# Layer-1 blocks: score order and banks, one low half earlier, a query product moved, routing in pieces

### Which function is being tuned?

```python
# layer-1 attention, for each of the 4 batches
q = rmsnorm((layernorm(x) @ Wq.T).reshape(.., 32, 128), q_norm_w)
k = rmsnorm((ctx @ Wk.T).reshape(.., 8, 128), k_norm_w)      # each group serves 4 heads
v = (ctx @ Wv.T).reshape(.., 8, 128)
scores = einsum('bhqd,bhkd->bhqk', q, k) / sqrt(128) + mask
x = x + einsum('bhqk,bhkd->bhqd', softmax(scores), v).reshape(..) @ Wo.T
# layer-1 feed-forward
h = layernorm(x)
s = sigmoid(h @ gate_w.T) + bias
topk_w, topk_idx = top_k(s, 4);  topk_w /= sum(topk_w) + 1e-20
x = x + sum over the 4 chosen e: topk_w[e] * (silu(h @ Wg[e].T) * (h @ Wu[e].T)) @ Wd[e].T
      + (silu(h @ Sg.T) * (h @ Su.T)) @ Sd.T
```

### What does the change do?

Four things. (1) At the head of a block the second half's last quarter (1,1) of head 0 goes to the ring's banks 4 and 5 (SPARE_HALF), the query product that stood between (0,1) and (1,1) comes after head 1's first quarter, and the first two steps' transposes are made for q = 0 first, each q after its own exponential. (2) VectorE takes the low half of each next head's first step one step ahead, before the row maxima and the additions of the step before it. (3) The query product of step 24 moves to step 21. (4) In the last block GpSimd normalises the six early rows in place of VectorE, the route's chain on VectorE is cut into pieces at five steps, with the gate one step earlier, and two of the six scatters come after the last rows' root. In the expert stage the low halves of the last tile's gate and up weights are taken by VectorE and not by GpSimd.

```diff
+        def half_of(j, q, h):
+            return SPARE_HALF if (j, q, h) == (0, 1, 1) else h
...
-        Q1_STEPS = {24: (1, 0), 25: (1, 1)}
+        Q1_STEPS = {21: (1, 0), 25: (1, 1)}
         Q1_FIRST = [(0, 0), (0, 1)]
...
         FIRST_HALVES = [(0, 0), (1, 0)]
+        SPARE_HALF = 2
...
         ROWS_IN = {t: 3 + t for t in range(EARLY)}
-        ROWS_NORMED = {t: t // 2 for t in range(EARLY)}
-        ROWS_X = {t: 2 + t for t in range(EARLY)}
-        ROOT_READY, LOGITS_AT, CHOICE_AT, PLACES_AT = 9, 9, 11, 14
+        ROWS_X = {t: 1 + t for t in range(EARLY)}
+        ROOT_READY, LOGITS_AT, CHOICE_AT, PLACES_AT = 9, 8, 10, 13
         ROUTE = {"X": ROWS_X, "L": {0: LOGITS_AT}, "N": {0: PLACES_AT}}
         SHARED_HIGHS = {10: 0, 11: 1, 12: 2, 13: 3}
-        SCATTERS_FIRST = 2
+        SCATTERS_FIRST, SCATTERS_ROOT = 2, 4
         XT = (4, 5)
...
         dma_gate, WDKV0 = dma_wdkv, 16
-        dve_xnat = sem("dve_xnat")
+        rows_normed = sem("rows_normed")
         pe_mx = sem("pe_mx")
...
                         root_of_rows(0, EARLY, m + 1)
+                        pool.wait_ge(pool_rstd, B * LN_PER_B + 1)
+                        for t in range(EARLY):
+                            pool.tensor_scalar(xe[:, t, :], xe[:, t, :], mv[:, t, 0:1], rstd[:, t:t + 1], ALU.subtract,
+                                               ALU.mult).then_inc(rows_normed, 1)
                         m += 1
...
                         split_o(1, 0, ld + 64, m + 2, [1])
-                        for t in range(SCATTERS_FIRST, EARLY):
+                        for t in range(SCATTERS_FIRST, SCATTERS_ROOT):
                             scatter(t)
                         root_of_rows(EARLY, TOK, m + 5)
+                        for t in range(SCATTERS_ROOT, EARLY):
+                            scatter(t)
                         number(tile_num, [[1, TILES]], 0, 0)
...
             gu_lows(1, range(4))
-            for j in range(TILES - 1):
+            for j in range(TILES - 2):
                 gu_lows(j + 2, range(4))
...
-                before = n - 1 if plan.order(j) != QUARTERS and n % 2 == 0 else n - 2
-                pe.wait_ge(dve_s, (u0_ + j) * 4 + (before + S0))
+                half = half_of(j, q, h)
+                if half != SPARE_HALF:
+                    before = n - 3 if j == 1 and n <= 2 else 1 if j == 0 and n == 2 else n - 2
+                    pe.wait_ge(dve_s, (u0_ + j) * 4 + (before + S0))
                 for i in range(2):
                     c0, n = CHUNKS[2 * h + i]
-                    dst = ps[:, 2 * h + i, 0:n]
+                    dst = ps[:, 2 * half + i, 0:n]
                     qs = slice(q * P, (q + 1) * P)
...
                     for i in range(min(2, TT - 2 * k)):
-                        t = 2 * k + i
-                        n = keys_in(t)
                         for q in range(QT):
-                            c = i * S + q * P
-                            ins = pe.transpose(ps[0:n, plan.bank(("T", s)), c:c + P],
-                                               probs[:, j % 2, q, t * P:t * P + n], ident)
+                            ins = transpose_p(s, i, q)
                     ins.then_inc(pe_pT, 1)
+                def transpose_p(s, i, q):
+                    j, k = divmod(s, STEPS)
+                    t = 2 * k + i
+                    n = keys_in(t)
+                    c = i * S + q * P
+                    return pe.transpose(ps[0:n, plan.bank(("T", s)), c:c + P],
+                                        probs[:, j % 2, q, t * P:t * P + n], ident)
...
                     scores(0, q, h)
-                    if between and q == 0:
-                        between(-1)
                 for j, i in plan.others(-1, SCORE_AT):
                     scores(j, *QUARTERS[i])
-                for s in range(AHEAD):
-                    transposes(s)
+                    if between and i == 0:
+                        between(-1)
+                pe.wait_ge(dve_s, u0_ * 4 + (4 + S0))
+                for q in range(QT):
+                    pe.wait_ge(act_p, u0_ * QT + q + 1)
+                    for s in range(AHEAD):
+                        if q == 0:
+                            ring_free(("T", s))
+                        for i in range(2):
+                            ins = transpose_p(s, i, q)
+                        if q == QT - 1:
+                            ins.then_inc(pe_pT, 1)
                 for s in range(BLOCK_STEPS):
...
-                pe.wait_ge(dve_xnat, t + 1)
+                pe.wait_ge(rows_normed, t + 1)
                 for k in range(KT):
...
                     exps(0, q)
-                    if between and q == 0:
-                        between(-1)
+                if between:
+                    between(-1)
                 for s in range(BLOCK_STEPS):
...
                 acc = (mx_a if h == 0 else mx)[:, p, q:q + 1]
-                dve.tensor_tensor_reduce(dst, s_half(h, w), mask_sb[:, q, k0_:k0_ + w], 1.0, first, ALU.add, ALU.max,
+                dve.tensor_tensor_reduce(dst, s_half(half_of(j, q, h), w), mask_sb[:, q, k0_:k0_ + w], 1.0, first, ALU.add, ALU.max,
                                          acc).then_inc(dve_s, 1)
...
                 for s in range(BLOCK_STEPS):
-                    lows(*divmod(s, STEPS))
+                    if s == 0 or s % STEPS:
+                        lows(*divmod(s, STEPS))
+                    if s + 1 < BLOCK_STEPS and (s + 1) % STEPS == 0:
+                        lows(*divmod(s + 1, STEPS))
                     for j in plan.heads_done(s):
...
-                    for t in placed(ROWS_NORMED, s):
-                        row_normed(t)
                     if s == CHOICE_AT:
-                        choices(0, EARLY)
+                        best_scores(0, EARLY)
+                    if s == CHOICE_AT + 1:
+                        chosen(0, EARLY)
+                    if s == CHOICE_AT + 2:
+                        by_expert_order(0, EARLY)
                     if s == PLACES_AT + 1:
                         places(0, EARLY, plan.bank(("N", 0)))
+                    if s == PLACES_AT + 2:
+                        place_numbers(0, EARLY)
+                    if s == PLACES_AT + 3:
+                        weights(0, EARLY)
...
-                dve.wait_ge(pool_rstd, B * LN_PER_B + (1 if t < EARLY else 2))
+                dve.wait_ge(pool_rstd, B * LN_PER_B + 2)
                 dve.tensor_scalar(xrow(t), source_row(t), mv[:, t, 0:1], rstd[:, t:t + 1], ALU.subtract,
-                                  ALU.mult).then_inc(dve_xnat, 1)
-            def choices(first, end):
+                                  ALU.mult).then_inc(rows_normed, 1)
+            def best_scores(first, end):
...
+            def chosen(first, end):
+                n = end - first
+                part = slice(first, end)
                 for t in range(first, end):
...
                                                            (E1, TOPK)), AX_X, ALU.add).then_inc(dve_sel, 1)
-                link(B, dve.tensor_reduce(wsum[:, part], best[:, part, 0:TOPK], AX_X, ALU.add))
-                link(B, dve.tensor_scalar(wsum[:, part], wsum[:, part], 1e-20, None, ALU.add))
-                link(B, dve.reciprocal(wsum[:, part], wsum[:, part]))
+            def by_expert_order(first, end):
+                n = end - first
+                part = slice(first, end)
                 dve.wait_ge(dve_sel, 1 if first == 0 else 2)
...
+            def weights(first, end):
+                n = end - first
+                part = slice(first, end)
+                link(B, dve.tensor_reduce(wsum[:, part], best[:, part, 0:TOPK], AX_X, ALU.add))
+                link(B, dve.tensor_scalar(wsum[:, part], wsum[:, part], 1e-20, None, ALU.add))
+                link(B, dve.reciprocal(wsum[:, part], wsum[:, part]))
                 link(B, dve.tensor_tensor(pick_k[:, part], picked[:, part],
...
+            def place_numbers(first, end):
+                n = end - first
+                part = slice(first, end)
                 dve.wait_ge(dve_run, 1 if first == 0 else 2)
...
                 low(xnT_all[1][:, :, cols], xnT_g[t], xnT_all[0][:, :, cols]).then_inc(dve_xlo, 1)
-            choices(EARLY, TOK)
+            best_scores(EARLY, TOK)
+            chosen(EARLY, TOK)
+            by_expert_order(EARLY, TOK)
             product(0)
             places(EARLY, TOK, U)
+            place_numbers(EARLY, TOK)
             product(1)
             tables()
+            weights(EARLY, TOK)
             for n in range(2, 4):
...
+            def last_gu_lows():
+                for i in range(4):
+                    cols = slice(512 * i, 512 * i + 512)
+                    dve.wait_ge(act_whg, 4 * TILES + i + 1)
+                    low(ew[TILES % 2][1][:, cols], gu_raw(TILES, i), ew[TILES % 2][0][:, cols]).then_inc(pool_wl, 1)
...
                 z_low_tile(j, 0)
+                if j == TILES - 2:
+                    last_gu_lows()
```

### Where does the old version spend its time?

One profiled execution on the slowest core, in us unless ns is written; L12 is line 12 of the kernel. 1 busy time (PEld: TensorE's weight loads), 2 busy tenths in 40 slices (PEclk: granted clock), 3 DMA queues, 4 the chain that ended last, 5 costly groups with the idle time before them and its releaser, 6 DMA issues. The chain is left out here.

```text
span 3757.6 us, 76922 instructions
## 1 busy us (share of the span) xinstructions
PE 3584.6 (95%) x24448; PEld 3222.9 (86%) x24448; DVE 2438.8 (65%) x5022; ACT 2161.2 (58%) x5205; POOL 1483.8 (39%) x1940
## 2 busy tenths in 40 slices
PE   7999998899999999999999999999999999988995
PEld 5777775799999999999989999999999999977995
DVE  5666674666666666666666666666666666665555
ACT  4888895455555555555555555555655555544773
POOL 4778797322223232222233222222422222244556
PEclk9999999999999999999999999999999999999998
DMA  9690000210011210100112001001210010125887
GB/s 363 246 325 7 36 1 18 80 34 28 28 32 41 74 40 28 33 28 28 36 51 73 29 28 33 28 28 40 87 33 28 28 33 28 51 90 207 281 281 251
DMA packets 99003, 302.01 MB, mean 80 GB/s; under 512 B 12064, under 2 KB 12064, under 8 KB 98080
## 3 DMA queue, kind: packets, MB, share of 16 engines
q1 hardware_dynamic: 93728, 283.29, 22.3%
q0 software_dynamic: 5120, 16.78, 1.3%
HBM read 233.97 MB, written 100.14 MB: 89 GB/s over the span
## 5 line engine op out<-in xcount | busy, mean ns | idle before, releaser
L1094 PE MATMUL ps<-arena_r 128*128 128x256 f32 (+3 forms) x17364 | 2695.5, 308 | 30.4 <-DVE arena_r L2144 17.1
L1094 PEld LDWEIGHTS ps<-arena_r 128*128 128x128 f32 (+1 forms) x17364 | 2358.0, 188 | 185.6 <-DVE arena_r L2144 25.0
L1743 ACT ACTIVATE arena_r<-ps 128x512 fp32r<-128x512 f32 (+6 forms) x1600 | 732.5, 474 | 672.6 <-PE ps L1437 377.3
L2144 DVE TENSOR_TENSOR arena_r<-ps,arena_r 128x512 fp32r<-128x512 f32 (+4 forms) x1524 | 786.3, 529 | 489.1 <-ACT arena_r L1743 487.3
L2192 DVE CUSTOM_DVE_ANT_0 arena_f<-ps,arena_f 128x801 f32<-128x801 f32 (+1 forms) x512 | 523.1, 1022 | 258.1 <-PE ps L1094 235.8
L840 POOL CAST arena_r<-arena_f 128x512 fp32r<-128x512 f32 x194 | 119.6, 617 | 1108.7 <-PE ps L1094 951.7
L1437 PE MATMUL ps<-arena_f 128*128 128x128 f32 (+1 forms) x3328 | 506.4, 274 | 44.9 <-DVE arena_r L2144 26.4
L1877 ACT ACTIVATE arena_f<-arena_f 128x1601 f32<-128x1601 f32 x256 | 418.0, 1633 | 129.4 <-DVE arena_f L2196 129.2
L1437 PEld LDWEIGHTS ps<-arena_f 128*128 128x128 f32 (+1 forms) x3328 | 379.1, 140 | 65.3 <-DVE arena_r L2144 36.1
L1743 ACT ACTIVATE arena_r<-arena_f 128x512 fp32r<-128x512 f32 (+1 forms) x741 | 383.5, 540 | 53.2 <-DVE arena_f L2696 42.2
L2218 DVE TENSOR_REDUCE arena_f<-ps 128x1 f32<-128x800 f32 (+1 forms) x256 | 252.0, 990 | 156.8 <-PE ps L1174 153.7
(11 more groups left out here) (191 smaller groups left out, 3104.5 us busy)
## 6 DMA issues: line engine op xcount, KB each, us to landing
xs_d<-arena_f SPq DMA_DIRECT2D x33, 1024.0 KB, 13.6
arena_f<-in_wq SPq DMA_DIRECT2D x66, 512.0 KB, 3.6
arena_f<-in_wo SPq DMA_DIRECT2D x64, 512.0 KB, 3.6
spare<-in_ctx_t SPq DMA_DIRECT2D x32, 800.5 KB, 8.0
arena_f<-in_wg SPq DMA_DIRECT2D x32, 512.0 KB, 5.2
arena_f<-in_wd SPq DMA_DIRECT2D x32, 512.0 KB, 3.7
arena_f<-in_wu SPq DMA_DIRECT2D x31, 512.0 KB, 6.1
arena_f<-xs_d SPq DMA_DIRECT2D x31, 512.0 KB, 4.0
```

Source lines behind the costliest of these rows:

```text
L1094: ins = pe.matmul(dst, left[a], right[c], start=start and n == 0, stop=stop and n == len(parts) - 1)
L1743: return act.activation(dst, src, ACT.Copy, **kw)
L2144: return dve.tensor_tensor(dst, src, raw(hi), ALU.subtract)
```

### What were the times without the change?

| what | value |
|---|---|
| time, median of 3 (lowest to highest) | 3757.91 us (3755.43 to 3758.1) |
| time of the profiled execution / its span | 3759.3 us / 3757.6 us |
| TensorE busy / weight loads | 3584.6 us (95%) / 3222.9 us (86%) |
| VectorE / ScalarE / GpSimd busy | 2438.8 us (65%) / 2161.2 us (58%) / 1483.8 us (39%) |
| mean granted TensorE clock | 0.989 of full speed |
| TensorE busy in 80 us within the blocks (1697 to 1777 us) | 78.14 us, clock 1.00 |

### What did the forecast say?

The prediction took TensorE to bound the blocks, busy 78.14 of 80 us. Its terms, 45 us in the blocks, 3 in the last block and 6 at the end, sum to 54 us, so 3704 us; range 3688 to 3730 us.

### Faster or slower?

New time over old: 0.9719, so faster.

The changed kernel takes 3651.82 us (median of 4, 3650.53 to 3653.72) against 3758.01 us: a ratio of 0.9719, with a 95% interval of 0.9702 to 0.9735.

A forecast was written before the change was run, and what follows sets the result against it.

The forecast's parts named there:

- four waits: TensorE's waits in each block: 0.23, 0.57, 0.68 and 0.39 us, 1.87 us in all, or 60 us over 32 blocks.
- the feared slower course: In the blocks, delayed maxima and normalisations on GpSimd make new TensorE waits, 1 us more per block, 3790 us; slower: chance 0.03.
- three quarters of the waits: In the blocks, the share of the 60 us of TensorE waits taken as won: 45 us.
- the transposes' later first group: At a block's head, the first two steps' transposes: their first group was to end about 0.3 us later.
- the delayed maxima: In the blocks, row maxima on VectorE were to be delayed by one low half, 0.65 us.
- the routing in pieces: In the last block, the routing chain cut into pieces, against VectorE low halves held up 1.63 and 2.33 us: about 3 us.
- gathers that begin earlier: At the end, GpSimd freed of the last tile's low halves begins some 5 to 9 us earlier: 6 us won.
- The count of 21 gathers behind the last result: At the end, 21 of the 32 gathers, about 1.27 us apart, start only after the last result has landed.

### Why the gain was twice what was predicted

The main cause: TensorE is full in the 32 attention blocks, and the change removed all four waits that it had in each. A block went from 83.2 to 80.3 us, which is 90 us of the 106 us; in the changed kernel none of the four is left. With all three block parts undone, and the routing and expert changes kept, the kernel took 3746.76 us on a chip where the kernel before took 3762.05 us: 92 us of the gain were gone.

- That TensorE bounds the blocks, and that each part of the change takes away one or two of its waits, was right. Undone singly, the head of the block (bank, query product and transposes) cost 37 us, the early low half 31 us and the query product at step 21 22 us; together they cost 92 us. Nothing was given back elsewhere: the feared slower course, later row maxima that make new waits, did not come.
- The term that was mis-sized is the price of the four waits. The prediction read 1.87 us a block from the idle time ahead of the matmuls, 60 us in all. The same waits leave gaps of 2.79 us in the weight loads, and a block shrank by 2.9 to 3.0 us. A matmul's record overlaps the next one's when they follow closely: a transpose's record is 0.27 us long, and four in a row take 0.60 us, so they start about 0.11 us apart. Before a wait the last one's record runs on by some 0.2 us into what is lost time already. Four waits hide 0.92 us so, and the 1.02 us less of busy time for the same 607 matmuls is about the same amount seen from the other side. The block lengths settle it: the head's two waits have gaps of 1.28 us in the weight loads and 0.80 us of idle time in the matmul rows, and with the head put back alone a block was 1.24 us longer. The Trainium skill, TensorE: Matmul & The Clock Gate, Step-by-step: what each phase is for, states that the drain of one matmul overlaps the start of the next in a stream, and that an isolated one cannot hide it; the trace is in line with it, with 0.20 to 0.24 us for each of these waits. That difference rests on the ends of matmul records, which the profile models; the longer block does not.
- The prediction then took only three quarters of the waits, for the transposes' later first group and for the delayed maxima. All of it came. Three quarters of 60 us is 45 us; 32 times 2.8 us, all of it, is 90 us. So of the 45 us that the blocks gave beyond the forecast, 15 us were this discount and 30 us the price of a wait.
- In the last block the prediction gave the routing in pieces (six of them, each at a step of its own) 3 us. No run shows them. From the last block's mark, its query transposes, to the last rows' statistics the kernel before took 99.5 us and the changed one 96.7 us, but two kernels with the same attention and routing code there took 98.9 us (the last tile's low halves back on GpSimd) and 99.9 us (the root put back), at granted clocks of 0.93 and 0.95 against 0.98. With all three block parts undone and the routing in pieces kept it was 100.9 us. Long waits for low halves stayed: the longest is 2.0 us where it was 2.3 us before the change.
- What was missed is behind the last block: 11.1 us between the last rows' statistics and their normalisation. The prediction put the move of the root (two short GpSimd instructions that the last rows' normalisation needs) ahead of eight scatters at nothing, without a reason. Each row tile has four scatters, so before the change 24 of them stood in GpSimd's queue at 1.27 us each, and TensorE waited 9.8 us for the rows. With the root put back behind all the scatters alone, VectorE's wait for it rose from 1.3 to 8.9 us, and the kernel took 3664.82 us (ratio to the kernel before 0.9742, against 0.9719 for the changed kernel). The other 3.4 us of the 12.3 us that VectorE waited before fit the earlier start of the scatters (76.9 instead of 80.1 us behind the mark), which was not tried alone.
- At the end the prediction gave 6 us to gathers that begin earlier. The tail shrank by 0.9 us. In the kernel before, GpSimd did set the start of the gathers: the first came 0.4 us after its last low half. What the prediction left out is that the gathers also wait for stored result rows, which landed hardly earlier: GpSimd, freed of the low halves, waited 10.4 us for them, and the first gather began 3.8 us after the last tile's transposes instead of 4.6 us. With the low halves given back to GpSimd it still began 3.8 us after them, and the kernel took 3652.9 us, the same. The count of 21 gathers behind the last result was also too high: the last store of result rows was issued at 3722.0 us, and 20 gathers started after that.

Summed: 90.0 us before the last block's mark, 2.8 in it, 11.1 behind it, and 0.8 and 0.9 us in the expert stage and the tail, 105.6 us between the two spans. The first and the third term are shown by undoing their causes, the third in its larger part. The 2.8 and 0.8 us are within what kernels with the same code there differ by. The routing in pieces and the row normalisations on GpSimd were not tried alone; what they are worth stays open, as does the share of each of the three pieces of the head.

### What carries over to other kernels?

Price a wait of a full TensorE by the gap in its weight loads, or by the length of one repeated block, and not by the idle time ahead of the matmul: these short waits cost half as much again (2.79 us against 1.87 us). In a loop that runs 32 times, four waits of half a microsecond were 2.4% of the kernel, and each went away by moving work that was already there. A gain of a few us in one stretch of one trace is to be held against the same stretch of kernels whose code is the same there. Before an engine is relieved, list everything that its next instruction waits for; and look for short instructions on which others wait behind a long queue of DMA issues.

### What did the runs show of the hardware?

In the ordinary blocks the granted clock was 1.00 in both kernels. After the long stall of the last rows it was lower. With the root behind the scatters TensorE was busy 4.49 of 10 us, and for the next 10 us it was granted 0.50 of full speed, the lower of its two levels (1.2 GHz). Windows of 10 us from 3285.7 us:

```profile
3285.70:3295.70 10.00, 4.49 (x20) 3.38 (x18) 1.36 (x4) 1.07 (x2) 7.70 (x10) 0.99 0.70 255
3295.70:3305.70 10.00, 9.12 (x33) 8.05 (x34) 5.31 (x21) 5.34 (x9) 0.41 (x2) 0.50 0.04 15
```

The kernel before shows the same around its stall:

```profile
3375.70:3385.70 10.00, 4.15 (x19) 3.10 (x17) 1.01 (x4) 0.71 (x2) 7.57 (x8) 0.97 0.69 256
3385.70:3395.70 10.00, 6.06 (x26) 5.67 (x27) 2.59 (x6) 2.77 (x6) 2.99 (x5) 0.50 0.21 79
```

The changed kernel, without such a stall, was granted 0.83 and 1.00 from 3285.7 us on:

```profile
3285.70:3295.70 10.00, 9.66 (x48) 8.03 (x47) 6.62 (x22) 5.23 (x9) 7.87 (x8) 0.83 0.49 187
3295.70:3305.70 10.00, 10.00 (x48) 8.32 (x47) 7.38 (x23) 2.24 (x4) 5.45 (x7) 1.00 0.36 134
```

Whether the stall cost more than its own length is not shown. From the statistics to the last tile's transposes the kernel with the root last took 324.6 us and the changed one 315.8 us, 8.8 us for 7.6 us of wait. But the stretch from the normalisation on took 314.2 and 313.9 us in the two kernels with the stall, and 313.1 us (changed), 311.7 us (last tile's low halves on GpSimd) and 311.7 us (all three block parts undone) in three without it. Those differ among themselves by 1.4 us, more than the 1.1 us in question.
